# Four weights prepared in halves, three products of zeros behind the first, and a one-row fix moved behind a sum

### Which function is being tuned?

```python
q, k, v = x @ Wq, fft(x @ Wk), fft(x @ Wv)
attn = cumsum(conj(fft(q)) * k * v, axis=-2)
x_hat = fft(x) + attn
source, target = fft(x @ Ws), fft(x @ Wt)
t_args = conj(source) * x_hat
h = relu([t_args.real, t_args.imag] @ W1 + b1) @ W2 + b2
x_hat = x_hat + target * complex(h) - source * t_args
x = layernorm(x + real(ifft(x_hat)))
gate, up = split(x @ dequant(gate_up).T)
y = (silu(gate) * up) @ dequant(down).T
out = layernorm(x + y / rms(y))
```

### What does the change do?

The loads, sums, differences, high and low parts of weights two to five are made in two halves of two chunks. The second weight's sums go ahead into the preparation of the first; the sums of weight w + 2 go into the middle of the spectral low parts of weight w. TensorE makes three products of zeros between the first weight and the second. ScalarE's code keeps its order, with two instructions for each whole one. Apart from this, VectorE's step `zfix0` moves from behind the split of block 3 to behind the first scaled sums of block 4.

```diff
+KEEP_WARM = 3
...
-            return [slice(k, k + 1) for k in range(KT)] if w == 0 else [slice(0, KT)]
-
-        def made(w, i=0):
-
-            return i + 1 if w == 0 else KT + w
-
-        W_MADE = KT + len(WEIGHTS) - 1
+            return [slice(k, k + 1) for k in range(KT)] if w == 0 else [slice(0, KH), slice(KH, KT)]
+
+        def made(w, i=-1):
+
+            return sum(len(chunks(v)) for v in range(w)) + i % len(chunks(w)) + 1
+
+        W_MADE = made(len(WEIGHTS) - 1)
...
+            def load_weight(w):
+                for h, ks in enumerate(chunks(w)):
+                    sp.dma_start(raw(w)[:, ks], wT[w, :, ks]).then_inc(ld_w[w][h], 16)
...
             for w in range(1, len(WEIGHTS)):
-                pool.wait_ge(w_hi[1], made(w))
-                nc.gpsimd.tensor_tensor(wbuf_half(w, 1, 1, slice(0, KT)), wraw(w, 1, slice(0, KT)),
-                                        wbuf_half(w, 0, 1, slice(0, KT)).bitcast(F32), ALU.subtract
-                                        ).then_inc(w_lo[1], 1)
+                for i, ks in enumerate(chunks(w)):
+                    pool.wait_ge(w_hi[1], made(w, i))
+                    nc.gpsimd.tensor_tensor(wbuf_half(w, 1, 1, ks), wraw(w, 1, ks), wbuf_half(w, 0, 1, ks).bitcast(F32),
+                                            ALU.subtract).then_inc(w_lo[1], 1)
...
             for i in range(KT):
                 if i:
-                    if i + 1 < KT:
-                        weight_sum(0, i + 1)
+                    weight_sum(*((0, i + 1) if i + 1 < KT else (1, 0)))
                     weight_lo(0, 0, i)
                     weight_lo(0, 1, i)
...
+            weight_sum(1, 1)
             for w in range(len(WEIGHTS)):
                 if w + 1 < len(WEIGHTS):
-                    weight_sum(w + 1, 0)
+                    weight_lo(w + 1, 0, 0)
                     weight_dif(w + 1, 0)
-                    weight_lo(w + 1, 0, 0)
+                    weight_lo(w + 1, 0, 1)
+                    weight_dif(w + 1, 1)
+                    spectral_lo(w, range(KH))
+                    if w + 2 < len(WEIGHTS):
+                        weight_sum(w + 2, 0)
+                        weight_sum(w + 2, 1)
+                    spectral_lo(w, range(KH, KT))
                 else:
...
-                spectral_lo(w)
+                    spectral_lo(w, range(KT))
...
                         scaled_sum(t, j, g, first)
+                        if first and (j, g) == (4, 1):
+                            extra(NT, ["zfix0"])
...
                         row_lo(t, SPLIT_AT[j])
-                        extra(NT, ["zfix0"])
                         continue
...
+            def warm_up(times):
+                for _ in range(times):
+                    nc.tensor.matmul(ps[:, NBANK - 1], zeros[:, 0:P], zeros[:, :], start=True, stop=True)
+
             pe.wait_ge(set_warm, 1)
-            for _ in range(WARM_UP):
-                nc.tensor.matmul(ps[:, NBANK - 1], zeros[:, 0:P], zeros[:, :], start=True, stop=True)
+            warm_up(WARM_UP)
 
             def spectral(w, k, p):
                 n = KT * w + k
-                if k == 0 or w == 0:
-                    pe.wait_ge(w_lo[p], made(w, k))
+                if k % KH == 0 or w == 0:
+                    pe.wait_ge(w_lo[p], made(w, k if w == 0 else k // KH))
...
+            warm_up(KEEP_WARM)
```

More of the change, by code:

```diff
@@ L311, in build @@
         ld_chunk = [sem(f"ld_w0_{k}") for k in range(KT)]
-        ld_w = [None] + [sem(f"ld_w{i}") for i in range(1, len(WEIGHTS))]
+        ld_w = [None] + [[sem(f"ld_w{i}_{h}") for h in range(2)] for i in range(1, len(WEIGHTS))]
         ld_stage, ld_u, ld_g, ld_res = sem("ld_stage"), sem("ld_u"), sem("ld_g"), sem("ld_res")
@@ L491, in _ @@
                 sp.dma_start(raw(0)[:, k], wT[0, :, k]).then_inc(ld_chunk[k], 16)
+            def load_weight(w):
+                for h, ks in enumerate(chunks(w)):
+                    sp.dma_start(raw(w)[:, ks], wT[w, :, ks]).then_inc(ld_w[w][h], 16)
             for w in (1, 2):
-                sp.dma_start(raw(w), wT[w]).then_inc(ld_w[w], 16)
+                load_weight(w)
             sp.dma_start(stage[:, :], xT[0]).then_inc(ld_stage, 16)
-            sp.dma_start(raw(3), wT[3]).then_inc(ld_w[3], 16)
+            load_weight(3)
             sp.dma_start(consts[:, :], cst).then_inc(ld_cst, 16)
@@ L501, in _ @@
             sp.wait_ge(w_dif, made(0, KT - 1))
-            sp.dma_start(raw(4), wT[4]).then_inc(ld_w[4], 16)
+            load_weight(4)
             def spill(t):
@@ L1193, in weight_sum @@
                 ks = chunks(w)[i]
-                dve.wait_ge(ld_chunk[i] if w == 0 else ld_w[w], 16)
+                dve.wait_ge(ld_chunk[i] if w == 0 else ld_w[w][i], 16)
                 if w:
-                    dve.wait_ge(w_lo[0], made(w - 1, KT - 1))
+                    dve.wait_ge(w_lo[0], made(w - 1, i if w > 1 else 2 * i + 1))
                 tt(wraw(w, 0, ks), raw_half(w, 0, ks), raw_half(w, 1, ks), ALU.add).then_inc(w_sum, 1)
@@ L1201, in weight_dif @@
                 if w >= 2:
-                    dve.wait_ge(w_lo[1], made(w - 2, KT - 1))
+                    dve.wait_ge(w_lo[1], made(w - 2, i if w > 2 else 2 * i + 1))
                 tt(wraw(w, 1, ks), raw_half(w, 0, ks), raw_half(w, 1, ks), ALU.subtract).then_inc(w_dif, 1)
@@ L1209, in weight_lo, with spectral_lo @@
                    ).then_inc(w_lo[p], 1)
-            def spectral_lo(w):
-                for k in range(KT):
+            def spectral_lo(w, ks):
+                for k in ks:
                     n = KT * w + k
```

### What does the profiler show before the change?

The page is one execution under the profiler, slowest core; times in us unless marked ns, Lnnn a source line. Parts: engine busy times, 40 slices in busy tenths (PEclk is TensorE's granted clock), DMA queues, the critical chain, the costliest instruction groups (busy, mean ns, idle before and its releaser), DMA issues.

```text
span 939.8 us, 12361 instructions
## 1 busy us (share of the span) xinstructions
PE 926.3 (99%) x4270; PEld 695.7 (74%) x4270; DVE 655.0 (70%) x1123; ACT 417.9 (44%) x710; POOL 207.9 (22%) x179
## 2 busy tenths in 40 slices
PE   8999999999999999999999999999999999999996
PEld 6988888888888888888888888886556555555553
DVE  7968888989877667112411346677988798798697
ACT  5623224232335445222523254655446646655546
POOL 1400000000220000720072000001763344334443
PEclk9999999999999999999999999999999999999998
DMA  7133120124786101110211021215321221201102
GB/s 295 58 122 112 68 90 22 67 112 138 257 296 202 36 1 46 45 45 1 90 45 45 0 89 54 88 31 174 77 58 41 73 68 46 76 15 49 43 1 90
DMA packets 44146, 76.70 MB, mean 82 GB/s; under 512 B 20288, under 2 KB 23232, under 8 KB 43072
## 3 DMA queue, kind: packets, MB, share of 16 engines
q1 hardware_dynamic: 39488, 59.30, 19.1%
q0 software_dynamic: 4608, 16.78, 5.2%
HBM read 50.90 MB, written 20.97 MB: 76 GB/s over the span
## 4 chain that ended last, share of the span: by engine, by line
PE 94%; DVE 2%; POOL 1%; issue 1%; ACT 1%; DMA 0%; SPq 0%; DVEq 0%; POOLq 0%; ACTq 0%
PE ps L1783 26%; PE ps L1781 26%; PE ps L1782 26%; PE ps L1945 8%; PE ps L1946 7%; DVE praw L1615 1%; DMA ev<-wT_d 0%; DVE wrk L1197 0%; POOL wrk L707 0%; DVE wrk L1203 0%; POOL arena L750 0%; POOL act_h L746 0%; DVE wrk L1463 0%; POOL wrk L714 0%; DVE arena L1208 0%
## 5 line engine op out<-in xcount | busy, mean ns | idle before, releaser
L1615 DVE SCALAR_TENSOR_TENSOR praw<-ps,gus,praw 128x512 f32<-128x512 f32 x264 | 184.3, 745 | 36.2 <-PE ps L1946 34.5
L1289 DVE TENSOR_TENSOR hid<-act_h,hid 128x512 fp32r<-128x512 f32 x64 | 45.4, 709 | 178.1 <-ACT hid L876 178.1
L1781 PE MATMUL ps<-rhs,arena 128*128 128x512 f32 x416 | 162.1, 390 | 0.0
L1782 PE MATMUL ps<-rhs,arena 128*128 128x512 f32 x416 | 162.0, 389 | 0.0
L1783 PE MATMUL ps<-rhs,arena 128*128 128x512 f32 x416 | 161.9, 389 | 0.0
L870 ACT ACTIVATE act_h<-ps,consts 128x512 f32<-128x512 f32 x64 | 44.1, 688 | 192.2 <-PE ps L1783 190.1
L851 ACT ACTIVATE ev<-ps 128x512 f32<-128x512 f32 x96 | 56.7, 597 | 142.3 <-PE ps L1783 119.9
L746 POOL TENSOR_TENSOR act_h<-act_h,praw 128x512 f32<-128x512 f32 x43 | 56.1, 1306 | 264.5 <-ACT act_h L1023 254.1
L1781 PE MATMUL ps<-arena 128*128 128x512 f32 (+1 forms) x224 | 113.5, 507 | 0.6 <-DVE arena L1220 0.2
L1781 PE MATMUL ps<-hid,arena 128*128 128x512 f32 x256 | 100.2, 391 | 0.0
L1782 PE MATMUL ps<-hid,arena 128*128 128x512 f32 x256 | 99.6, 389 | 0.0
(11 more groups left out here) (220 smaller groups left out, 1772.0 us busy)
## 6 DMA issues: line engine op xcount, KB each, us to landing
raw_w<-w_d POOLq DMA_DIRECT2D x32, 512.0 KB, 5.2
stage<-xT_d SPq DMA_DIRECT2D x4, 1024.0 KB, 4.8
spill_t<-wrk SPq DMA_DIRECT2D x8, 512.0 KB, 3.1
spill_g<-ev SPq DMA_DIRECT2D x8, 512.0 KB, 3.7
spill_u<-wrk SPq DMA_DIRECT2D x8, 512.0 KB, 2.6
stage<-spill_t SPq DMA_DIRECT2D x4, 1024.0 KB, 6.1
stage<-spill_u SPq DMA_DIRECT2D x8, 512.0 KB, 3.8
stage<-spill_g SPq DMA_DIRECT2D x8, 512.0 KB, 4.6
```

Source lines behind the costliest of these rows:

```text
L1289: tt(hid[:, j % 2, 1], act_h[:, :], hid[:, j % 2, 0].bitcast(F32), ALU.subtract).then_inc(dve_b, VB.step(f"lo{j}"))
L1615: stt(acc(t, j, i), ps[:, bank[first][name, j, g]], gus[:, 2 * j + i, g:g + 1], acc(t, j, i), ALU.mult, ALU.add).then_inc(dve_c, VC.step(f ...
L1781: nc.tensor.matmul(o, w_h, x_h, start=first, stop=False)
L1782: nc.tensor.matmul(o, w_h, x_l, start=False, stop=False)
```

### How fast was the old version?

| | before |
|---|---|
| time, median of 3 | 941.84 us (941.09 to 941.88) |
| the profiled execution: time, span | 941.88 us, 939.8 us |
| TensorE busy | 926.3 us (99%) |
| VectorE busy | 655.0 us (70%) |
| ScalarE busy | 417.9 us (44%) |
| GpSimd busy | 207.9 us (22%) |
| mean granted clock of TensorE | 0.995 |

### Did it help?

The edit hardly moved the run time (+0.38%).

| | before | after |
|---|---|---|
| time, median of 6 executions each | 941.86 us (941.09 to 941.96) | 945.69 us (944.13 to 945.96) |
| ratio to before | | 1.0038, 95% interval 1.0028 to 1.0049 |
| the profiled execution: time, span | 941.88 us, 939.8 us | 945.66 us, 943.8 us |
| TensorE busy, mean granted clock | 926.3 us, 0.995 | 927.5 us, 0.996 |

The change made the kernel 3.8 us slower. The times after lie in two groups, four executions at 945.7 to 946.0 us and two at 944.13 us; the experiment that fills TensorE's idle time shows what parts them.

The account below looks back on a forecast made before the run. The prediction took TensorE, busy 99% of the span, to bound the kernel. Later projections +1.2, clock +0.7 x 1.5 and fix -0.7 gave +1.5 us, 943.3 us, between 940.4 and 944.8 us.

Parts of the forecast that it names:

- The early start of the second weight: At the kernel's start: the 1.84 us wait and low clock vanish; second weight starts about 1.3 us earlier at full clock.
- this lead does not reach the projections: At the projections: their first product needs VectorE's low parts, so they start at 42.2 us, 1.2 us later.
- VectorE's wait for ScalarE: Before the spectral low parts: VectorE waits about 0.6 us for ScalarE's conversions, four times, 2.4 us.
- VectorE's work stays the same: On VectorE before the projections: work unchanged, an idle stretch of 0.74 us lost, start about 0.2 us sooner.
- the start of the projections: After the fifth weight: 40.7 + 2.4 - 0.9 = 42.2 us, 1.2 us later.
- slack: At the projections before the change: low part ready at 40.7 us, TensorE began at 41.02 us, only 0.3 us between.
- The fall of the clock: At the projections: TensorE idles some 2 us, the clock may fall, costing 1.5 us; chance 70%.
- The fix: Feed-forward part: one-row operation holding VectorE 1.76 us, moved behind one sum, gives back about 0.7 us.

### Why was the prediction wrong?

The main cause of the measured outcome is the order on ScalarE. The change put the second half of each weight's difference on VectorE right ahead of the spectral low parts, while ScalarE still converted that half before the second spectral part. With nothing but ScalarE's order mended, the changed kernel took 940.10 us instead of 945.69 us: all of the loss and 1.5 us more.

- **The early start of the second weight was foreseen rightly.** It was put 1.3 us earlier, at full clock; it started at 14.64 instead of 16.08 us, with a granted clock of 1.00.
- **That this lead does not reach the projections, because VectorE sets their start, was right.** VectorE's wait for ScalarE was put at 0.6 us, four times; the trace after has 0.58 us, four times.
- **The step that failed is "VectorE's work stays the same".** The prediction let every operation of VectorE keep its length and put the start of the projections at 42.2 us; it came at 43.77 us. The main part of the missing 1.57 us are three sums of 1.17 instead of 0.68 us, 1.47 us together. Another 0.25 us is the time from the end of VectorE's low part (43.52 us) to TensorE's start. In the kernel before it was 0.3 us and the prediction read all of it as slack, but 0.25 us passes even where TensorE waits for nothing else, so only some 0.1 us was slack. Small differences take off the rest. A sum reads two SBUF operands, and each of these three started within GpSimd's subtraction, which the change had cut in two: its second half (17.05 to 18.35 us) was under way when the sum came at 17.73 us, behind VectorE's idle time. With the sums moved behind GpSimd's subtraction they took their normal time and the projections started 0.95 us earlier; with VectorE's idle time gone, the sum started first and GpSimd was held instead (2.43 instead of 1.30 us). The Trainium skill, page "SBUF — State Buffer", section "Who interferes with whom", says that a VectorE instruction with two SBUF inputs contends with a GpSimd instruction that reads SBUF, and that the order of issue decides who is blocked. The traces agree on both: the spectral low parts, with one operand in PSUM, keep 0.68 us beside GpSimd, and the order of start decided the loser, in the changed kernel and in the one with ScalarE's order mended.
- **The fall of the clock was right in kind and size.** The prediction gave a fall behind some 2 us of idle time 70% and put it at 1.5 us; the idle time was 1.97 us, the granted clock behind it 0.53, and it cost 1.6 us in four of six executions. With nine further products in that idle time the projections began at the same moment, and all seven executions took 943.98 to 944.28 us.
- **The fix was put at -0.7 us, and that step failed as well.** With the fix alone moved the kernel took 941.53 against 941.62 us; the interval, 0.9 us either way, would hide 0.7 us, so the traces decide. The operation did shrink from 1.76 to 0.67 us, TensorE's wait behind it went and TensorE was 0.6 us ahead, but it then waited 0.63 us for GpSimd, whose chain of the last half spectrum began at 678.33 us as before (678.25). The prediction took a wait on the path for one whose removal lasts, and did not ask what ends last 16 us further on.

Together: the projections 2.75 us later and 1.6 us by the clock make the 4.4 us by which the changed kernel is late ahead of the fix; 0.4 us of it comes back in the feed-forward part, and 4.0 us is the difference of the two spans. Whether those 0.4 us are the fix's is open, since the halves were not run without it. The prediction had 1.2 us for the start, 1.05 us for the clock (70% of 1.5) and -0.7 us for the fix. The sum was thus low at all three: by 1.6 us at the start, by 0.55 us at the clock (an average stood for a fall that came in four of six executions), and by 0.3 us or more at the fix.

### What carries over to other kernels?

When work is cut in halves and moved up on one engine, walk through the list of its partner as well: an engine that runs in order turns one early wait into a wait for everything behind it, and both lists have to be re-ordered together. Where VectorE and GpSimd both work on SBUF, ask of each pair which starts first; a short idle time on VectorE can hand the start to GpSimd and cost as much again. A lead is worth only what the last wait lets through, so carry it on to the next point where the two chains meet, and look there whether the idle time gathers in one piece long enough for the clock to fall.

### What did the runs show of the hardware?

The same idle time does not always bring the same clock. In the kernels whose TensorE waited 1.97 us ahead of the projections, 12 of 21 executions made a slower group, whose median was 1.5 to 1.6 us above that of the others (four of six of the changed kernel, six of ten with the sums moved, two of five without zeros). In the three kernels where that idle time was filled or was 0.65 or 1.36 us, none of 27 did. The profile of the changed kernel shows the low level behind the idle time, and those of the other two, both from the lower group, show 1.00. What decides it within one kernel was not looked into.

GpSimd's subtraction of 128x512 took 1.30 us with VectorE on a spectral low part (one operand in PSUM) or held in a sum, 1.61 us when it started within a difference of VectorE, and 2.43 us when two sums of VectorE ran beside it. VectorE's sums were not slowed at all in the last case.
